# Normalised token tiles: transposes by DMA on SyncE's queue in place of TensorE transposes and copies out of PSUM

### What does this kernel compute?

```python
def _L0_attn_ref(x, Wq, Wk, Wv, Wfc, bfc, gamma, beta):
    q, k, v = x @ Wq, x @ Wk, x @ Wv              # (written as einsums)
    scores = einsum('bnk,bmk->bnm', q, k) * scale
    att = softmax(where(causal, scores, -inf))
    out = einsum('bnm,bmv->bnv', att, v)
    out = _layer_norm(out + v, gamma, beta)
    return out @ Wfc + bfc
...
x = x + _layernorm(_L0_attn_ref(_layernorm(x), Wq, Wk, Wv, Wfc, bfc, gamma, beta))
x = x + _layernorm(_L0_ffn_ref(_layernorm(x), base_W, base_b, shared_A, shared_B,
                               routed_A, routed_B, router_W, router_b))
```

### Which lines change?

The 8 TensorE transposes and the ScalarE copy of each of the 64 token tiles go away, with their semaphores and their turns in the two PSUM banks for transposes. In their place SyncE issues one transposing DMA from xhat (SBUF) to xT (SBUF) for each tile, after the tile's store to vscr and the load of the tile three ahead. xT has two buffers instead of one. The store of xT to kscr is issued one tile later than its transpose (at once for the last tile of a block). VectorE's write of xhat for tile k now waits for the transposing DMA of tile k - 2, where it waited for TensorE. A small constant tile (betB) moves onto another buffer to make room.

```diff
--- before.py
+++ after.py
@@ -111,7 +111,6 @@
         lora = sb("lora", [128, NCH * NLR], BF16)
         l2 = sb("l2", [128, D], BF16)
         cc = sb("cc", [128, D], BF16)
-        betB = sb("betB", [128, NCH * 128], BF16)
         ident = sb("ident", [128, 128], BF16)
         maskb = sb("maskb", [128, 256], BF16)
         gamT = sb("gamT", [128, NCH], F32)
@@ -124,7 +123,7 @@
         tokb = sb("tokb", [128, TG * D], BF16)
         xs = [sb(f"xs{i}", [128, D], F32) for i in range(3)]
         xhat = [sb(f"xhat{i}", [128, D], BF16) for i in range(2)]
-        xT = sb("xT", [128, D], BF16)
+        xT = [sb(f"xT{i}", [128, D], BF16) for i in range(2)]
         hw = sb("hw", [128, TG * 128], BF16)
         hwT = sb("hwT", [128, TG * 128], BF16)
         lg = sb("lg", [128, TG * 6], F32)
@@ -151,6 +150,7 @@
         wfc = sb("wfc", [128, NCH * D], BF16, st0)
         wvt = [sb(f"wvt{i}", [128, D], BF16, st0) for i in range(2)]
         bfcB = sb("bfcB", [128, D], F32, st0)
+        betB = wvt[1]
         st0.close()
         ring = [sb(f"ring{i}", [128, NCH * D], BF16) for i in range(RING)]
         aT = sb("aT", [128, TG * D], BF16)
@@ -166,14 +166,14 @@
         d_wlate = sem("d_wlate")
         d_xs = [sem(f"d_xs{i}") for i in range(3)]
         d_vst = [sem(f"d_vst{i}") for i in range(2)]
-        d_kst = sem("d_kst")
+        d_kst = [sem(f"d_kst{i}") for i in range(2)]
+        d_xt = [sem(f"d_xt{i}") for i in range(2)]
         d_mst = sem("d_mst")
         d_ring = [sem(f"d_ring{i}") for i in range(RING)]
         d_xo = [sem(f"d_xo{i}") for i in range(TG)]
         d_xr = [sem(f"d_xr{i}") for i in range(2)]
         d_out = [sem(f"d_out{i}") for i in range(2)]
 
-        p_xt = sem("p_xt")
         p_m = sem("p_m")
         p_cc = sem("p_cc")
         p_wt = sem("p_wt")
@@ -191,7 +191,6 @@
         p_f = sem("p_f")
 
         a_xr = sem("a_xr")
-        a_xt = sem("a_xt")
         a_m = sem("a_m")
         a_wt = sem("a_wt")
         a_w2 = sem("a_w2")
@@ -289,10 +288,6 @@
                                       in_=src[:, i * 128:(i + 1) * 128], identity=ident[:])
                 mm.then_inc(done, 1)
 
-            def pre(k):
-                need(v_xh, k + 1)
-                transposes(xhat[k % 2], 8, p_xt, a_xt, k + 1)
-
             def dense(b, lhs, wten, stop=True):
 
                 for h in range(2):
@@ -308,7 +303,6 @@
                     claim(j, a_m, i + 1)
                 for c in range(NCH):
                     if first:
-                        pre(c)
                         need(d_wqk[c], 32)
                     for j, i in enumerate(rows):
                         for h in range(2):
@@ -456,25 +450,16 @@
             pe.wait_ge(d_id, 32)
             score_matrix([0, 1, 2], True)
             score_matrix([3, 4, 5], False)
-            for k in range(8, 12):
-                pre(k)
             score_matrix([6, 7], False)
-            for k in range(12, 16):
-                pre(k)
             queries(0, range(4))
             for g in range(NG):
                 u0, u1 = UG[g], UG[g + 1]
                 for u in range(u0, u1):
                     scores(u)
-                    ks = pre_tiles(g, u - u0)
-                    for k in ks[:1]:
-                        pre(k)
                     if u - 1 >= u0:
                         probs(u - 1)
                     if u - 2 >= u0:
                         values(u - 2)
-                    for k in ks[1:]:
-                        pre(k)
                 if g == 0:
                     weights()
                 yt(g, 0)
@@ -551,12 +536,6 @@
                     act.wait_ge(v_xst, k + 1)
                     rstd(LX, k, a_xr)
 
-            def x_copy(k, b):
-                act.wait_ge(p_xt, k + 1)
-                if k > 0:
-                    act.wait_ge(d_kst, 16 * k)
-                act.activation(out=xT[:], in_=psT[b][:], func=AF.Copy).then_inc(a_xt, 1)
-
             def matrix_out(i, j):
                 act.wait_ge(p_m, i + 1)
                 act.activation(out=ring[0][:, i * D:(i + 1) * D], in_=ps[j][:],
@@ -625,22 +604,16 @@
             x_rstd(0)
             for k in range(8):
                 x_rstd(k + 1)
-                x_copy(k, nt % 2)
-                nt += 1
             for j in range(3):
                 matrix_out(j, j)
             for j in range(3):
                 matrix_out(3 + j, j)
             for k in range(8, 12):
                 x_rstd(k + 1)
-                x_copy(k, nt % 2)
-                nt += 1
             for j in range(2):
                 matrix_out(6 + j, j)
             for k in range(12, 16):
                 x_rstd(k + 1)
-                x_copy(k, nt % 2)
-                nt += 1
             for j in range(4):
                 q_out(0, j)
             for g in range(NG):
@@ -649,16 +622,9 @@
                     ks = pre_tiles(g, u - u0)
                     for k in ks:
                         x_rstd(k + 1)
-                    b = nt
-                    nt += len(ks[:1])
                     if u - 1 >= u0:
                         pt_copy(u - 1)
                     exps(u)
-                    for k in ks[:1]:
-                        x_copy(k, b % 2)
-                    for k in ks[1:]:
-                        x_copy(k, nt % 2)
-                        nt += 1
                 if g == 0:
                     for i in range(NCH):
                         tcopy(wvt[i % 2][:], D, p_wt, i + 1, a_wt)
@@ -733,7 +699,7 @@
             def x_hat(k):
                 v.wait_ge(a_xr, k + 1)
                 if k >= 2:
-                    v.wait_ge(p_xt, k - 1)
+                    v.wait_ge(d_xt[k % 2], 16 * (k // 2))
                     v.wait_ge(d_vst[k % 2], 16 * (k // 2))
                 v.tensor_scalar(out=xhat[k % 2][:], in0=xs[k % 3][:], scalar1=ln_col(LX, k, 0),
                                 scalar2=ln_col(LX, k, 4), op0=ALU.subtract,
@@ -966,7 +932,8 @@
                         sp.wait_ge(d_mst, 16)
                         src = mscr
                     elif kind == "K":
-                        sp.wait_ge(d_kst, 16 * 8 * (b + 1))
+                        sp.wait_ge(d_kst[0], 16 * 4 * (b + 1))
+                        sp.wait_ge(d_kst[1], 16 * 4 * (b + 1))
                         src = kscr[b]
                     else:
                         sp.wait_ge(d_vst[0], 16 * 4 * (b + 1))
@@ -988,27 +955,40 @@
                              ).then_inc(d_vst[k % 2], 16)
                 x_load(k + 3)
 
+            def x_turn(k):
+
+                if k >= 2:
+                    sp.wait_ge(d_kst[k % 2], 16 * (k // 2))
+                sp.dma_start_transpose(out=xT[k % 2][:].rearrange("p (c t) -> p c t", t=128),
+                                       in_=xhat[k % 2][:]).then_inc(d_xt[k % 2], 16)
+
             def xt_store(k):
                 b, s = divmod(k, 8)
-                sp.wait_ge(a_xt, k + 1)
-                sp.dma_start(out=kscr[b][:, s * D:(s + 1) * D], in_=xT[:]).then_inc(d_kst, 16)
+                sp.wait_ge(d_xt[k % 2], 16 * (k // 2 + 1))
+                sp.dma_start(out=kscr[b][:, s * D:(s + 1) * D], in_=xT[k % 2][:]
+                             ).then_inc(d_kst[k % 2], 16)
+
+            def x_out(k):
+                x_store(k)
+                x_turn(k)
+                if k % 8 > 0:
+                    xt_store(k - 1)
+                if k % 8 == 7:
+                    xt_store(k)
 
             for k in range(3):
                 x_load(k)
             for k in range(8):
-                x_store(k)
-                xt_store(k)
+                x_out(k)
             ring_loads(8)
             for k in range(8, 12):
-                x_store(k)
-                xt_store(k)
+                x_out(k)
             sp.wait_ge(a_m, NCH)
             sp.dma_start(out=mscr, in_=ring[0][:]).then_inc(d_mst, 16)
             done["m"] = 0
             ring_loads(8)
             for k in range(12, 16):
-                x_store(k)
-                xt_store(k)
+                x_out(k)
             done["q"] = 0
             ring_loads(16)
             nk = 16
```

### Where does the old version spend its time?

One profiled execution on the slowest core, in us unless ns is written; L12 is line 12 of the kernel. 1 busy time (PEld: TensorE's weight loads), 2 busy tenths in 40 slices (PEclk: granted clock), 3 DMA queues, 4 the chain that ended last, 5 costly groups with the idle time before them and its releaser, 6 DMA issues.

```text
span 2034.8 us, 26335 instructions; the slowest of 8 cores (2006.6 to 2034.8 us)
## 1 busy us (share of the span) xinstructions
PE 1661.5 (82%) x9136; PEld 821.6 (40%) x9136; DVE 934.2 (46%) x1639; ACT 736.4 (36%) x1321; POOL 69.1 (3%) x127
## 2 busy tenths in 40 slices
PE   3334498798699769986999779998999988999984
PEld 1112244344344334443444334444444444444441
DVE  2212725465456454545536453354433463433463
ACT  1122244344343433343433443334333343333342
POOL 3000000100100000001000000000100001000000
PEclk8567799899899989998999989999999999999996
DMA  9986511561573166316633164431434413434101
GB/s 191 198 237 226 174 62 43 186 226 63 172 232 136 63 220 215 133 54 205 213 149 116 73 224 169 166 125 62 166 127 163 159 70 126 164 125 166 42 22 42
DMA packets 58210, 290.16 MB, mean 143 GB/s; under 512 B 7504, under 2 KB 7648, under 8 KB 47840
## 3 DMA queue, kind: packets, MB, share of 16 engines
q1 hardware_dynamic: 39168, 234.90, 33.4%
q0 software_dynamic: 18912, 53.58, 10.5%
HBM read 247.12 MB, written 52.43 MB: 147 GB/s over the span
## 4 chain that ended last, share of the span: by engine, by line
PE 59%; DMA 11%; DVE 11%; ACT 8%; issue 5%; DVEq 5%; ACTq 1%; SPq 0%; POOL 0%; POOLq 0%
PE psC L375 22%; PE psA L355 8%; PE psB L355 8%; DMA kscr<-s_xT 7%; PE psT L288 5%; DVEq L718 4%; PE psB L300 4%; PE psA L300 3%; PE psC L300 3%; DVE s_bns L716 3%; DMA s_xs<-xkv 2%; DVE s_acc L804 2%; ACT s_fb L538 2%; PE psA L336 2%; PE psB L336 2%
## 5 line engine op out<-in xcount | busy, mean ns | idle before, releaser
L375 PE MATMUL psC<-s_ring,s_PT 128*128 128x512 bf16 x2112 | 494.1, 387 | 5.8 <-DVE s_acc L771 4.9
L546 ACT ACTIVATE s_PT<-psT 128x1024 bf16<-128x1024 bf16 (+2 forms) x144 | 137.2, 953 | 500.8 <-PE psT L288 500.7
L375 PEld LDWEIGHTS psC<-s_ring,s_PT 128*128 128x128 bf16 x2112 | 205.0, 100 | 235.1 <-issue 26.5
L771 DVE SCALAR_TENSOR_TENSOR s_acc<-s_acc,s_al,psC 128x1024 f32<-128x1024 f32 x112 | 143.4, 1280 | 267.7 <-PE psC L375 267.7
L355 PE MATMUL psA<-s_ring,s_qT 128*128 128x512 bf16 x1088 | 248.9, 382 | 1.3 <-ACT s_qT L569 1.3
L355 PE MATMUL psB<-s_ring,s_qT 128*128 128x512 bf16 (+1 forms) x1088 | 243.0, 378 | 0.0
L288 PE MATMUL psT<-s_ident,s_xhat 128*128 128x128 bf16 x512 | 49.3, 254 | 204.1 <-DVE s_xhat L738 151.0
L524 ACT ACTIVATE s_lns<-s_lns,s_cst 128x1 f32<-128x1 f32 x192 | 56.1, 292 | 366.7 <-DVE s_lns L723 197.3
L355 PEld LDWEIGHTS psB<-s_ring,s_qT 128*128 128x128 bf16 x1088 | 109.3, 101 | 123.4 <-issue 11.1
L355 PEld LDWEIGHTS psA<-s_ring,s_qT 128*128 128x128 bf16 x1088 | 106.6, 98 | 129.4 <-issue 4.3
L288 PEld LDWEIGHTS psT<-s_ident,s_xhat 128*128 128x128 bf16 x512 | 38.4, 114 | 227.3 <-issue 226.2
(11 more groups left out here) (143 smaller groups left out, 1917.0 us busy)
## 6 DMA issues: line engine op xcount, KB each, us to landing
s_ring<-kscr SPq DMA_DIRECT2D x36, 2048.0 KB, 8.2
s_ring<-vscr SPq DMA_DIRECT2D x36, 2048.0 KB, 9.4
s_xs<-xkv SPq DMA_DIRECT2D x64, 512.0 KB, 6.9
vscr<-s_xhat SPq DMA_DIRECT2D x64, 256.0 KB, 5.7
kscr<-s_xT SPq DMA_DIRECT2D x64, 256.0 KB, 3.6
s_xres<-xkv POOLq DMA_DIRECT2D x32, 512.0 KB, 4.6
out<-s_fb POOLq DMA_DIRECT2D x32, 512.0 KB, 2.9
s_ring<-mscr SPq DMA_DIRECT2D x7, 2048.0 KB, 7.8
```

What stands on the lines that cost most here:

```text
L375: mm = pe.matmul(out=ps[2][:, h * 512:(h + 1) * 512], lhsT=PT[u % 2][:, k * 128:(k + 1) * 128], rhs=v[:, k * D + h * 512:k * D + (h + 1) * ...
L546: act.activation(out=dst, in_=psT[nt % 2][:, 0:n], func=AF.Copy).then_inc(done, 1)
L771: v.scalar_tensor_tensor(out=a, in0=a, scalar=f, in1=ps[2][:], op0=ALU.mult, op1=ALU.add).then_inc(v_acc, 1)
```

### What were the times without the change?

| | |
|---|---|
| time, median of 3 runs (lowest to highest) | 2028.56 us (2028.36 to 2212.36) |
| profiled execution: its own time, span of the slowest core | 2036.38 us, 2034.8 us |
| spans of the 8 cores | 2006.6 to 2034.8 us |
| granted TensorE clock, mean of a core | 0.918 to 0.932 |
| busy: TensorE, VectorE, ScalarE, GpSimd | 82%, 46%, 36%, 3% |
| TensorE busy in 0:89, 89:254, 254:492, 492:1042, 1042:2034 us | 28.73, 71.52, 199.83, 467.75, 893.65 us |
| DMA share in the same stretches | 1.01, 0.75, 0.36, 0.48, 0.34 |
| DMA in all | 290.16 MB in 58210 packets |

### What happened to the run time?

New time over old: 0.9771, so faster.

| | before | after |
|---|---|---|
| time, median (lowest to highest), 4 runs each | 2028.46 us (2021.62 to 2212.36) | 1979.64 us (1978.52 to 1980.92) |
| ratio to before, 95% interval | 1 | 0.9771 (0.9745 to 0.9796) |
| spans of the 8 cores | 2006.6 to 2034.8 us | 1953.5 to 1977.0 us |
| granted TensorE clock, mean of a core | 0.918 to 0.932 | 0.920 to 0.932 |

The change makes the kernel 2.3% faster, 46 us by the ratio. The mean clock of a whole execution is nearly the same before and after. Ratios leave out executions in which one die ran at a lower clock, such as that of 2212.36 us.

What follows compares the result with a forecast made beforehand. Bounds: one xT buffer's store up to about 90 us, with DMA engines full; TensorE, stopping for tiles, after 254 us. Terms 37 + 36 + 20 = 93 us gave 1935 us, range 1865 to 2120 us.

Steps and rivals of the forecast that it cites:

- The term of TensorE's work: Groups 0 to 5: about three quarters of 49.3 us of TensorE transposes come off the path, some 37 us.
- The term of the waits: After 254 us: half of TensorE's stops for xhat (42.4 us) and the PSUM bank (30.5 us) go, 36 us.
- The start, 20 us: Start: 20 us gained of 204.1 us idle before the transposes, as weights' loads fill the DMA engines either way.
- The price of the transposing DMA: SyncE's queue: each of 64 transposing DMAs assumed to take about twice the 3.6 us landing of a same-size store.
- The bad case: First 24 tiles at 15 us or more, group 0 late by 130 to 200 us: about 2130 us; slower 0.25.

### Why was the prediction right in its direction and too large in its size?

**The main cause.** The kernel became 46 us faster (ratio 0.9771, 0.9745 to 0.9796) because TensorE's program no longer waits for xhat, the normalised token tile, in the middle of a unit. Before, TensorE computed a unit's scores, then waited for the token tile to transpose it, and only then went on to the transposed probabilities of the unit before and the values of the one before that, which were ready. With that wait alone put back into the kernel after, and no transposes, the time is 2025.85 us, 0.9977 of before (0.9938 to 1.0016): no gain is left that is clear of the noise. In groups 1 to 5, where all but 4 us of the gain lies (1053.7 us before, 1001.2 after, one traced execution each), the wait brings back 44.4 of 52.5 us. Putting back the transposes alone brought 3.6 us there, ScalarE's copies alone 0.5 us; both are within the 4 us by which executions of the same code differ there. Seen from the other end, a kernel that still has the wait gains 8.1 us in these groups (1053.7 to 1045.6) by losing the transposes, the copies and the single buffer and taking on the transposing DMAs.

**What the wait costs.** TensorE in groups 1 to 5, median of the 8 cores, added up from the traces:

| kernel | busy, us | its stops, us | granted clock |
|---|---|---|---|
| before | 914.4 | 137.7 | 0.947 |
| after | 884.8 | 115.7 | 0.957 |
| after, wait for xhat back, no transposes | 897.6 | 147.8 | 0.943 |
| after, idle transposes back, no wait | 901.5 | 103.4 | 0.961 |

The wait put back adds 32.1 us of stops. It also makes the same instructions take 12.8 us longer, at the lower granted clock. Together that is its 44 us: a list of waits shows only the first part. The rows of before and after alone would give 29.6 us of the gain to busy time, the transposes' own; the two kernels with one part put back show that removing the transposes was not worth that much.

**Faster, as forecast, at 1979.64 us and not at 1935.** The time lies in the stated range of 1865 to 2120 us; 93 us were forecast and 46 came.

**The term of TensorE's work, 37 us, was the worst sized.** It took the busy time of the transposes in groups 0 to 5 as time on the path. Idle transposes at the same places, which wait for no tile, cost 3.6 us in the trace of groups 1 to 5. The step that failed is that work taken from TensorE comes off the path: in the stage that carries token tiles TensorE stops in any case, and of the added work 12.3 us went into stops that became shorter. By the timed runs of that kernel, ratio 0.9858 (0.9806 to 0.991), the work would cost some 18 us; but the cores whose granted clock stayed at 0.92 or more took 1957 to 1978 us in its two longer runs, as in the kernel after (1953.5 to 1979.4), and the excess lies in cores with 0.908 to 0.913.

**The term of the waits, half of 72.9 us, was about right in size, and a little low.** The prediction counted half of TensorE's stops for xhat and for the PSUM bank, since the row maximum in VectorE's program would become the next wait. So it did: 72.9 us of these stops gave way to 47.2 us of waits for probabilities from 254 us to about 1100. The wait put back alone is worth 44.4 us, not 36. VectorE still normalises the token tile before it takes the unit's row maximum, and its own waits for the tile's load (37.4 us between 365 and 1115 us) and for the transposing DMA (19.3 us) come ahead of the probabilities:

```profile
DVE s_bns L682 <- DMA s_xs<-xkv: 37.4, 9, 6.2
...
DVE s_xhat L704 <- DMA s_xT<-s_xhat: 19.3, 5, 9.2
```

**The start, 20 us, gave 3.9,** the second term that was far too large. The prediction read the store of the one xT buffer as the limit there and took off a part because the DMA engines are full. The runs show that how soon tiles and M's first rows come is not what ends the start. With TensorE's path and two buffers for the first 16 tiles, M's first rows came 39 us sooner than in the kernel after and the start ended 3.7 us sooner. With one 4 MB load (fp32 in DRAM) issued at 219 us and not at 17, the start ended 10.9 us sooner. For the first tiles the transposing DMAs took more than the second buffer gave: M's first rows came after 80.4 us before, 59.9 with two buffers alone and 98.5 after the change. One of the first tiles took about 23 us in place of 9.4, since SyncE issued each store behind the next tile's transpose, and the DMA share from 120 to 250 us rose from 0.68 to 0.91 on core 0.

**The price of the transposing DMA was assumed, and the assumption held in the groups.** "About twice" the landing of the store, 3.6 us, was said, from no row, so that it held is in part luck; 15 us or more was the way to the slower side. Lines of the DMA issues after, whole kernel, then 365 to 1115 us, then the first 100 us (count, median us to landing):

```profile
s_xT<-s_xhat SPq DMA_TRANSPOSE x64, 4.9
```

```profile
s_xT<-s_xhat SPq DMA_TRANSPOSE x32, 6.5
```

```profile
s_xT<-s_xhat SPq DMA_TRANSPOSE x5, 20.5
```

The bad case did happen in the first 100 us, at 20.5 us. It did not spread as the prediction feared, for how soon a tile comes is not what ends the start, and once the weights are in, the tiles come about as often as before: the tiles made in group 1 on core 7 at intervals of 3.5 to 15.6 us, before of 3.5 to 12.2. Of the engines' time a transposing DMA took 1.8 us, 143 GB/s for its 256 KB. The Trainium skill, Advanced Engine Details and Errata, section X-Bar Transpose (TRN2), says that transposing DMAs are as fast as regular ones and expects 350 to 400 GB/s; this trace does not agree, at 143 GB/s among other traffic and with 1.9 us for its packets where those of a plain store of the same size took 0.8.

**The second buffer** was part of the same change and is not the main cause: the kernel before with two xT buffers took 2021.4 and 2029.0 us, beside 2026.8 to 2037.9 us, and 6.3 us less than before in groups 1 to 5.

**What stays open.** 4 of the 52.5 us of groups 1 to 5 are not accounted for by the three parts put back one at a time; they were not put back together, and 4 us is no more than such stages differ from one execution to the next. Whether the idle transposes have a part in the lower granted clock of some cores is not known. A kernel that keeps its transposes on TensorE but places them behind the ready work of the unit was not tried; it would show how much of the gain needs the transposing DMAs at all.

### What carries over to other kernels?

In an engine that runs a fixed program, a wait in the middle of ready work can cost far more than the work behind it, here 44.4 us against 3.6: put the wait alone and the work alone back to see which of the two a removal was worth, before busy time is counted as gain. Where the engine also stops for something else, busy time taken from it can turn into more idle time of the same engine. In a stage whose DMA engines are full, try first to move out a load that is needed later; single pieces that land sooner gained little here.

### What did the runs show of the hardware?

- A transposing DMA of 128x1024 bf16 goes in packets of 256 bytes, 1024 of them (packets under 512 B rose from 7504 to 75088 for 64 such DMAs). It took 1.8 to 1.9 us of the 16 engines' time, a plain store of the same size 0.8. It landed in 4.9 us at the median, and in 20.5 us for the five in the first 100 us, while the weights came in on the other queue.
- Issuing one held SyncE for 1.5 us at the median and for up to 17.2 us (the second one, at 18.5 us), where the issue of a store of the same size took 0.3 us before:

```profile
L962 SPq DMA_TRANSPOSE s_xT<-s_xhat x64: 1217/1542/17172, 11.5 to 1180.5; - x64
```

- In the first 100 us SyncE's queue had the same share of the DMA engines as before (31.0% and 31.7%) and moved 7.24 MB in place of 9.96, while GpSimd's queue moved 11.59 MB in place of 9.47: the stores' landing in the start rose to 15 to 22 us, and the 4 MB load on the other queue landed after 85.6 us in place of 112.3. SyncE's queue then carried small packets and also fewer tiles; which of the two gave the other queue its room is not shown.
- With TensorE stopped for 32.1 us more in groups 1 to 5, its granted clock there was 0.943 in place of 0.957, and the same 4780 instructions were busy for 897.6 us in place of 884.8.
